# Replicating dt and dtx of a selective scan from SBUF to SBUF in groups of 32 channels, with a new order of all engines

### Which function is being tuned?

```python
# block 0, attention half (block 1: the same kind, 128 channels, y = C * sum(h) + D * xs)
xc = silu(conv(x @ W_in) + conv_b);  x_dbl = xc @ W_x
dt = softplus(dt_raw @ W_dt + b_dt);  A = -exp(A_log)
def step(h, inp):
    x_t, dt_t, B_t, C_t = inp
    dA = exp(dt_t[..., None] * A)
    h = dA * h + dt_t[..., None] * B_t[:, None, :] * x_t[..., None]
    return h, einsum('bds,bs->bd', h, C_t)
y = (ys + D_param * xc) * silu(z);  x = x + ga * (y @ W_out)
# block 0, experts: 8 experts, top 2, plus a shared one; block 1: 8 experts, top 2
```

### What does the change do?

The stores of dt and dtx to DRAM, their DRAM buffers and the loads of 512 KB go away. Each group of 32 channels is copied straight from its SBUF rows into the 4 partitions per channel, as one transfer of 32 x 4 rows of 1 KB, so a chunk of block 0 has 16 transfers (8 of dt, 8 of dtx) for 4 stores and 4 loads. Semaphores are per pair of groups, so that exp and product can start on the first pair. dt, dtx and ddx1 get a second buffer. Channels stand in their natural order, so a row permutation of weights and one weight copy in a pack (64 KB, `w_out1_x`) go away. The task lists of all engines are replaced by new ones, the order of the initial loads among them (before: first, x, conv0, mix0, rows, low, moe0, blk1, x_rest, mods; after: rows, first, mix0, x, conv0, moe0, blk1, low, x_rest, mods), and 160 filler matmuls of 128x128, spread unevenly, are put in front of claims of PSUM banks (KEEP_WARM was empty).

```diff
-            def step_store(src, dst, s_ready, s_done):
-                def f(c, m):
+            def spread(dst, src):
+                return sp.dma_start(dst, src.unsqueeze(1).broadcast_to([R, SLO, src.shape[-1]]))
+
+            def step_rep(src, dst, s_ready, s_used, s_done):
+                def f(c, m, k):
+                    n = E0[c]
+                    g = KPH * m + k
                     sp.wait_ge(s_ready, c + 1)
-                    sp.dma_start(dst[c][m], src[:, m, 0:E0[c]]).then_inc(s_done[c % 2][m], 16)
+                    wait(sp, s_used, PC0 * (c - 1))
+                    spread(dst[:, c % 2, n * g:n * g + n], src[R * k:R * k + R, c % 2, m, 0:n]
+                           ).then_inc(s_done[c % 2][m][k // KPP], 16)
                 return f
-
-            def step_load(src, dst, s_stored, s_used, s_done):
-                def f(c, m):
-                    n = KPH * E0[c]
-                    sp.wait_ge(s_stored[c % 2][m], done(c))
-                    wait(sp, s_used, PC0 * (c - 1))
-                    rows_in = src[c][m].rearrange("(r k) t -> r (k t)", k=KPH)
-                    sp.dma_start(dst[:, c % 2, n * m:n * m + n], rows_in.unsqueeze(1).broadcast_to([R, SLO, n])
-                                 ).then_inc(s_done[c % 2][m], 16)
...
             def exp0(p, i):
-                if ip == 0 and k % KPH == 0 and i == 0:
-                    act.wait_ge(s_dtld[c % 2][k // KPH], done(c))
+                if ip == 0 and i == 0:
+                    act.wait_ge(s_dtrep[c % 2][k // KPH][k % KPH // KPP], done(c, KPP))
...
             def product(p):
-                if ip == 0 and k % KPH == 0:
-                    dve.wait_ge(s_dtxld[c % 2][k // KPH], done(c))
+                if ip == 0:
+                    dve.wait_ge(s_dtxrep[c % 2][k // KPH][k % KPH // KPP], done(c, KPP))
...
-KEEP_WARM = ()
+KEEP_WARM = (0, 5, 1, 0, 2, 0, 0, 0, 0, 4, 1, 0, 0, 0, 0, 0, 0, 0, 0, 0, 0, 0, 0, 2, 14, 3, 0, 0, 0, 2, 0, 1, 0,
...
-        return a.reshape(-1, R, KPH, SLO, SHI).transpose(1, 3, 0, 2, 4).reshape(P, -1)
+        return a.reshape(-1, KPH, R, SLO, SHI).transpose(2, 3, 0, 1, 4).reshape(P, -1)
```

More of the change, by code:

```diff
@@ L36 @@
 KPH = P // R
+KPP = KPH // 2
 TAPS0 = 4
@@ L86 @@
     "moe0": (("w1", (NE + 2) * P), ("w2", (NE + 1) * D)),
-    "blk1": (("w_x_in1", D), ("w_z1", D), ("w_x1b", NS), ("w_out1", D), ("w_out1_x", D), ("gate_w1", NE), ("w_e1", NE * D)),
+    "blk1": (("w_x_in1", D), ("w_z1", D), ("w_x1b", NS), ("w_out1", D), ("gate_w1", NE), ("w_e1", NE * D)),
 }
@@ L122, in tasks @@
     each("sp", "rows0 c0", N0)
-    each("sp", "dt_store0 dtx_store0 dt_load0 dtx_load0", N0, H0)
+    each("sp", "dt_rep0 dtx_rep0", N0, H0, KPH)
     each("pe", "spread_b", N0, IP)
@@ L138, in tasks @@
     each("pool", "dtx1", N1)
-    each("sp", "rows1 b1 d_store1 d_load1 store", N1)
+    each("sp", "rows1 b1 store", N1)
+    each("sp", "dt_rep1 dtx_rep1", N1, KPH)
     for q in range(NP1):
@@ L162 @@
     "sp": {
-        "load": (1, 0, 2, 4, 3, 8, 9, 5, 6, 7),
[10 rows of a table removed]
-        "store": (69, 71, 72, 73, 74),
+        "load": (3, 1, 4, 0, 2, 8, 9, 7, 5, 6),
[8 rows of a table added]
+        "store": (112, 133, 134, 135, 136),
+        "dt_rep1": (82, 83, 84, 85, 93, 94, 100, 101, 104, 105, 106, 107, 114, 115, 121, 122, 124, 125,
+            126, 127),
+        "dtx_rep1": (78, 79, 80, 81, 96, 97, 98, 99, 108, 109, 110, 111, 117, 118, 119, 120, 128, 129,
+            130, 131),
     },
@@ L178 @@
         "constants_rest": (1,),
-        "w_conv0": (5,),
-        "diag_d": (6,),
-        "fold_out0": (19,),
+        "w_conv0": (6,),
+        "diag_d": (3,),
+        "fold_out0": (18,),
         "fold_moe0": (20,),
         "w_conv1": (7,),
[L184 to L187, removed]
[8 rows of a table removed]
+        "fold_blk1": (19,),
+        "var_eps": (2, 8, 11, 14, 40, 63, 91, 118, 55, 79, 103, 131, 122, 140, 160, 166, 169),
+        "rstd": (4, 9, 12, 15, 41, 66, 92, 119, 56, 80, 105, 132, 123, 141, 161, 167, 170),
+        "shift": (5, 10, 13, 16, 42, 67, 93, 120, 57, 81, 106, 133, 124, 142, 162, 168, 171),
[8 rows of a table added]
     },
@@ L198 @@
         "silu_c": (0,),
-        "neg_a": (3,),
-        "low_rank": (6,),
-        "norm": (1, 11, 12, 15, 87, 142, 210, 251, 136, 188, 232, 290, 316, 318, 329, 369, 373),
[17 rows of a table removed]
[L219 to L226, removed]
[8 rows of a table removed]
+        "neg_a": (1,),
+        "low_rank": (7,),
+        "norm": (2, 11, 12, 14, 87, 149, 205, 258, 125, 177, 232, 291, 264, 313, 365, 367, 371),
[17 rows of a table added]
+        "silu_h": (95, 96, 101, 110, 116, 156, 158, 161, 167, 169, 212, 213, 217, 222, 229, 267, 268,
+            277, 279, 282),
+        "xz1": (133, 188, 250, 299, 300),
+        "abs1": (137, 199, 254, 303, 319),
+        "softexp1": (138, 201, 256, 304, 320),
+        "softln1": (139, 202, 257, 305, 322),
+        "xdbl1": (135, 200, 255, 302, 308),
+        "cmat": (136, 198, 259, 306, 337),
[8 rows of a table added]
     },
@@ L237 @@
         "mods_a": (2,),
-        "mods_b": (11,),
+        "mods_b": (10,),
         "neg_a": (3,),
         "gates": (12,),
[L241 to L249, removed]
[11 rows of a table removed]
-        "split": (99, 100, 101, 102, 185, 186, 187, 188, 275, 276, 277, 278, 350, 351, 352, 353),
[13 rows of a table removed]
-        "route": (81, 82, 83, 84, 85, 86, 87, 88, 89, 90, 91, 92, 93, 94, 95, 96, 97, 98, 167, 168, 169,
[8 rows of a table removed]
+        "stats": (0, 4, 6, 7, 71, 155, 242, 331, 137, 214, 300, 398, 338, 423, 486, 497, 520),
+        "aggr": (1, 5, 8, 9, 72, 156, 243, 332, 138, 215, 302, 399, 339, 424, 487, 498, 521),
+        "dt0": (11, 46, 73, 148),
+        "ygate0": (67, 151, 236, 324),
+        "residual0": (70, 154, 241, 330),
+        "shared": (128, 210, 296, 394),
+        "hws": (132, 211, 297, 395),
+        "residual_moe0": (136, 213, 299, 397),
+        "product": (13, 14, 17, 20, 23, 26, 29, 32, 35, 38, 41, 44, 48, 51, 54, 57, 60, 63, 66, 74, 77,
[11 rows of a table added]
+        "split": (99, 100, 101, 102, 184, 185, 186, 187, 268, 269, 270, 271, 366, 367, 368, 369),
[13 rows of a table added]
+        "route": (80, 81, 82, 83, 84, 86, 87, 88, 89, 90, 91, 92, 93, 94, 95, 96, 97, 98, 166, 167, 168,
[8 rows of a table added]
     },
@@ L289 @@
         "gate_rows": (12,),
-        "low_rank": (6,),
-        "xnT": (2, 13, 14, 21, 36, 68, 99, 127, 63, 91, 119, 148, 160, 163, 176, 188, 195),
-        "xs0": (4, 5, 15, 16, 18, 19, 24, 27),
-        "zs0": (3, 17, 22, 28),
-        "xdbl0": (7, 20, 30, 42),
-        "dtpre0": (8, 23, 31, 59),
-        "out0": (35, 62, 97, 123),
-        "combT0": (41, 72, 103, 131),
-        "spread_b": (9, 10, 26, 33, 43, 60, 76, 90),
-        "sums0": (25, 29, 32, 34, 39, 48, 55, 61, 70, 81, 88, 93, 98, 107, 118, 121),
@@ L310 @@
-        "out1": (146, 152, 166, 185, 190),
-        "combT1": (165, 169, 178, 192, 200),
-        "bias1": (167, 170, 180, 193, 201),
-        "sums1": (126, 134, 145, 149, 156, 162, 179, 183, 186, 187),
-        "expert1": (168, 171, 172, 173, 174, 175, 181, 182, 184, 191, 194, 197, 198, 199, 202, 203),
-        "logits": (37, 69, 100, 128, 161, 164, 177, 189, 196),
+        "low_rank": (7,),
+        "xnT": (2, 13, 14, 18, 36, 68, 98, 129, 60, 89, 119, 154, 132, 166, 180, 183, 187),
+        "xs0": (4, 5, 16, 17, 19, 20, 26, 27),
@@ new lines @@
+        "zs0": (3, 15, 22, 28),
+        "xdbl0": (6, 21, 30, 41),
+        "dtpre0": (8, 23, 33, 59),
+        "out0": (35, 67, 97, 123),
+        "combT0": (42, 73, 103, 135),
+        "spread_b": (9, 10, 29, 32, 46, 61, 80, 92),
+        "sums0": (24, 25, 31, 34, 40, 50, 58, 63, 71, 84, 90, 96, 101, 114, 118, 121),
+        "h1": (38, 39, 44, 48, 52, 70, 72, 76, 82, 85, 100, 102, 106, 110, 113, 131, 133, 137, 139,
+            145),
+        "cb": (43, 47, 51, 54, 55, 74, 75, 79, 83, 87, 104, 105, 109, 112, 116, 136, 138, 144, 146,
+            148),
@@ new lines @@
+        "second0": (45, 49, 53, 56, 57, 77, 78, 81, 86, 88, 107, 108, 111, 115, 117, 141, 142, 147, 149,
+            151),
+        "xz1": (62, 91, 120, 155, 157),
+        "dtpre1": (66, 94, 124, 158, 159),
+        "xdbl1": (64, 95, 125, 160, 163),
+        "cmat": (65, 93, 126, 162, 164),
+        "out1": (128, 161, 173, 178, 184),
+        "combT1": (140, 168, 186, 191, 194),
+        "bias1": (143, 169, 188, 193, 196),
+        "sums1": (122, 127, 150, 156, 165, 171, 176, 177, 179, 182),
@@ L316 @@
+        "expert1": (152, 153, 170, 172, 174, 175, 190, 192, 195, 197, 198, 199, 200, 201, 202, 203),
+        "logits": (37, 69, 99, 130, 134, 167, 181, 185, 189),
     },
@@ L319 @@
 BANKS = (
-    "01230123012312031031022021021030301133131301230123120212010101012013013213213213131312310302020202031013013213"
-    "021130300001031020321023230120333312313110210303"
-)
-KEEP_WARM = ()
```

(150 more changed lines are left out.)

16 lines of the change are left out of this document (removed), and 150 rows, old and new, of tables (KEEP_WARM, PLANNED).

### Where does the old version spend its time?

How to read it: one execution, slowest core, us unless ns; L and a number is a source line. 1 busy time by engine, 2 the same in 40 slices (tenths; PEclk the granted TensorE clock), 3 DMA queues, 4 the chain that set the end, 5 groups by cost and what they waited for, 6 DMA issues and landing times. The chain is left out here.

```text
span 337.7 us, 4451 instructions; the slowest of 8 cores (334.2 to 337.7 us)
## 1 busy us (share of the span) xinstructions
PE 244.1 (72%) x1198; PEld 153.4 (45%) x1198; DVE 261.1 (77%) x648; ACT 212.1 (63%) x445; POOL 171.5 (51%) x231
## 2 busy tenths in 40 slices
PE   5699989964686688876394795867649797094793
PEld 5467656532444555554252473545426352032431
DVE  1012288998899978899989889758889777999677
ACT  1514599894679757689786781877988534262110
POOL 7523676766345566357647235663777233374100
PEclk9585896965599755599878767678969657658559
DMA  5951911556600027340003200024000442000000
GB/s 133 244 176 64 270 41 67 140 177 174 199 5 2 0 93 181 102 112 2 0 0 113 110 1 0 0 54 167 1 2 2 103 166 70 16 1 1 2 16 23
DMA packets 12747, 25.56 MB, mean 76 GB/s; under 512 B 1673, under 2 KB 7473, under 8 KB 12594
## 3 DMA queue, kind: packets, MB, share of 16 engines
q1 hardware_dynamic: 12722, 25.28, 25.9%
...
## 5 line engine op out<-in xcount | busy, mean ns | idle before, releaser
L852 POOL TENSOR_TENSOR sums<-h,c_rep 128x512 f32<-128x512 f32 x64 | 81.1, 1269 | 57.9 <-DVE h L1193 55.3
L1193 DVE TENSOR_TENSOR_SCAN h<-da,carry,u 128x256 f32<-128x256 f32 x96 | 66.7, 732 | 0.2
L984 ACT ACTIVATE da<-dt_rep,pack_mix 128x256 f32<-128x256 f32 x128 | 56.2, 498 | 10.6 <-DVE h L1193 7.3
L1178 DVE TENSOR_TENSOR u<-dtx_rep,b_rep 128x512 f32<-128x512 f32 x64 | 44.0, 691 | 8.4 <-DMA dtx_rep<-dtx 6.1
L873 POOL TENSOR_TENSOR u<-dtx_rep,dt_rep 128x512 f32<-128x512 f32 x16 | 20.5, 1295 | 21.8 <-DVE sums L1209 21.8
L891 ACT ACT_TABLE_LOAD x24 | 30.8, 1283 | 0.4
L913 ACT ACTIVATE xn<-x,shift,rstd 128x128 f32<-128x128 f32 x32 | 14.1, 485 | 26.3 <-POOL shift L826 26.3
L1527 PE MATMUL mm<-sums,state_sum 128*32 128x256 f32 x256 | 23.7, 503 | 7.9 <-POOL sums L852 7.9
L1581 PE MATMUL mm<-hB,pack_moe 128*128 128x256 f32 x80 | 26.8, 473 | 2.2 <-ACT h_act L1032 1.4
L873 POOL TENSOR_TENSOR u<-rep 128x256 f32<-128x256 f32 (+1 forms) x24 | 21.8, 923 | 6.8 <-DVE sums L1209 6.5
L1447 PE MATMUL mm<-ident,xn 128*128 128x128 f32 x32 | 10.2, 414 | 20.8 <-ACT xn L913 18.9
(11 more groups left out here) (181 smaller groups left out, 505.9 us busy)
## 6 DMA issues: line engine op xcount, KB each, us to landing
...
dt<-dt SPq DMA_DIRECT2D x8, 128.0 KB, 2.2
dtx<-dtx SPq DMA_DIRECT2D x8, 128.0 KB, 3.0
...
```

The lines of the kernel that those rows point to most:

```text
L852: pool.tensor_tensor(sums0[:, p % SP0, :, 0:n], h[:, p % HP, :, 0:n], v, ALU.mult).then_inc(s_hc, 1)
L984: ins = act.activation(da0[:, p % DP0, i, 0:n], dt_rep[:, c % 2, n * k:n * k + n], ACT.Exp, scale=a0[:, k, s:s + 1])
L1178: dve.tensor_tensor(u[:, p % UB, :, 0:n], dtx_rep[:, c % 2, n * k:n * k + n].unsqueeze(1).to_broadcast([P, 2, n]), b_rep[:, ip, :, 0:n], A ...
L1193: ins = dve.tensor_tensor_scan(h[:, p % HP, i, 0:n], da0[:, p % DP0, i, 0:n], u[:, p % UB, i, 0:n], carry0[:, ring, i:i + 1] if c else 0.0 ...
```

### What were the times without the change?

| | value |
|---|---|
| time, median of 3 runs | 339.22 us (338.87 to 339.26) |
| profiled execution: its own time / span of its slowest core | 339.48 us / 337.7 us |
| spans of the eight cores | 334.2 to 337.7 us |
| busy: VectorE, TensorE, ScalarE, GpSimd | 77%, 72%, 63%, 51% of the span |
| mean granted TensorE clock of the cores | 0.729 to 0.762 |
| moved by DMA | 25.56 MB, 12747 packets |

### What was expected?

The prediction took VectorE as the limit from about 44 us, running nearly without a gap until about 210 us. It summed 339.2 - 4.5 (start of the first chunk) - 1.5 (fillers) to about 333 us, range 326 to 340.

### Faster or slower?

The kernel now needs 2.7% less time.

| | before | after |
|---|---|---|
| time, median | 339.05 us (338.73 to 339.26, 4 runs) | 330.12 us (329.25 to 331.22, 4 runs) |
| ratio | | 0.9725, 95% interval 0.9696 to 0.9754 |
| span of the slowest core | 337.7 us | 328.0 us |
| VectorE idle in that span (span less busy time) | 76.6 us | 65.8 us |
| granted TensorE clock of the cores | 0.729 to 0.762 | 0.794 to 0.873 |

The change saves 8.9 us. Medians are of all runs; ratios leave out runs in which the cores of a die ran slower at a lower clock, so the two can differ by some tenths of a per cent. The page of the kernel after, slowest core (core 0): busy rows, slices, chain, and the costliest of the groups that are new.

A forecast was written before the change was run, and what follows sets the result against it.

The forecast's parts named there:

- The first product waits for dtx to reach its four partitions; this will take about 6 us instead of 11.75: First chunk, VectorE: two small direct transfers replace store, landing and second issue before the first product, gaining 5 to 6 us.
- Those 5 to 6 us stay won to the end: First chunk's earlier start on VectorE, the limit from about 44 us, counted in the kernel's time: net about -4.5 us.
- Later chunks have landed long before they are used, so nothing is won there: Block 0, chunks after the first: their transfers land long before use, so earlier landing gains nothing.
- Loading mix0 ahead of x and conv0 makes both 1.1 us later, and this counts in the sum: Initial loads: mix0 (319 KB) at 297 GB/s goes ahead of x and conv0, delaying both by 1.1 us.
- The fillers give 1.5 us net: TensorE: a tenth more clock returns some 4 us of 44 on the chain; delayed real matmuls leave -1.5 us net.
- 48 us forecast: TensorE: fillers stand in front of real matmuls, about 160 x 0.3 = 48 us of added work.
- the way to a slower time that the prediction named: Start's gain absorbed later, fillers delay matmuls VectorE needs, 16 issues per chunk hold SyncE's queue: about 343 us; slower 0.22.
- -4.5 and -1.5 us: The sum's two terms: -4.5 us net for first chunk's transfers and load order, -1.5 us net for fillers on TensorE.

### Why was the prediction right in sum and wrong in its parts?

The main cause of the measured outcome (339.05 to 330.12 us) is that parts of the change hold only together. With the new order and the fillers but dt and dtx through DRAM the kernel took 340.7 us; with the new order and the direct transfers but no fillers 339.9 us; the kernel before took 339.7 us. So in the new order either part, taken out, costs the whole gain: the direct transfers bring data as early as that order asks for it, and the fillers keep TensorE's clock up where VectorE waits for it. In the old order the transfers alone gave 338.4 us and the fillers alone 352.1 us. What the new order does by itself is not shown: the new order with neither of them, and the old order with both, were not run, and the lists and the fillers were never laid out anew for a kernel with a part missing. Idle time of VectorE, averaged over the cores, says where the gain arises: of 12.6 us saved, 4.7 lie in the first 44 us, 2.7 of them are lost again by 100 us, and 10.7 come after 210 us. The prediction looked for its main gain at the start.

**The first product waits for dtx to reach its four partitions; this will take about 6 us instead of 11.75: right.** It took 4.6 us, and the first product started at 36.2 instead of 43.1 us. With the change's order and fillers but the path through DRAM it started at 42.9 us again (mean of the cores, 35.9 after the change), so the path was what made it late.

**Those 5 to 6 us stay won to the end: this step failed.** With the direct transfers alone in the old order the first product was 6.3 us earlier and the kernel 1.3 us faster (ratio 0.9974, 0.9956 to 0.9992). VectorE then waited 3.5 and 2.5 us for ScalarE. ScalarE had other work until 36 us, so it started its exp only 3.1 us earlier, lost 1.5 of them waiting for the second half of dt, and has table loads and the next chunk's activations ahead of the work that VectorE needs. In the new order more stays but not all: with the first chunk direct and the others through DRAM, the first product was 6.6 us earlier than with all through DRAM and the kernel 4.6 us faster, or 1.1 us by the mean end of the cores. The prediction priced a wait of VectorE without looking at how far the engine behind it could follow.

**Later chunks have landed long before they are used, so nothing is won there: failed.** It was true of the old order and was read from its trace. In the new order, with only the first chunk direct and the rest through DRAM, the kernel took 336.1 us, 6 us more than with all direct; VectorE, ScalarE and GpSimd then waited up to 3.0, 4.7 and 4.3 us at a time for later transfers. A change that replaces the order also replaces the slack of the old profile. Part of the 6 us may be the clock, which was also lower there.

**Loading mix0 ahead of x and conv0 makes both 1.1 us later, and this counts in the sum: the delay came, its price did not.** VectorE's first instruction on x starts at 6.7 instead of 5.3 us (mean of the cores), but ScalarE's first activation behind the first transpose starts at 11.7 us in both kernels, and the first dt at 29.3 us in both. The head has another price, which the prediction did not have: the new list of VectorE puts a copy that waits for TensorE ahead of dt. Without the first 13 fillers the first dt starts at 33.0 us, and the kernel takes 332.6 us, 2.5 us more.

**The fillers give 1.5 us net: the term that was mis-sized most.** Their cost in TensorE's time was judged well (48 us forecast, 52.3 us measured), their effect was not: in the new order they are worth 9.7 us, in the old one they cost 12.3 us. In the new order they lift the clock where TensorE stands on the chain: on one core it is 1.00 and 0.92 in two stretches where it is 0.85 and 0.70 without them, and a pair of expert matmuls takes 1.05 instead of 2.00 us. The Trainium skill states the mechanism in TensorE: Matmul & The Clock Gate, section "What's actually happening": the default is the throttled state and activity releases it. The trace agrees: with the fillers as added activity the mean clock of the cores is 0.794 to 0.873, without them 0.749 to 0.783. In the old order the clock rises as well (0.82 against 0.75) and the kernel gets slower, since 19 of them in a row hold TensorE for 6.1 us, and the transpose behind them starts only as they end, 6.2 us later than without them. So the way to a slower time that the prediction named, fillers delaying matmuls that VectorE waits for, is real: 343 us was its price for the changed kernel, 352 us were measured in the old order. In the new order the same 19 end before the transpose's input is there.

That the clock has a part in the 9.7 us is shown for the matmuls on the chain by their durations; how much of the 9.7 us is the clock and how much a shift in the order of arrivals was not separated. The sum of the prediction, 333 us with 326 to 340, held by luck in good part: the transfers were overrated by themselves and the fillers underrated, and the two errors offset each other. -4.5 and -1.5 us were forecast, -8.9 us measured.
